# Moving 70 key, value and weight loads from ScalarE's DMA queue to SyncE's, beside the transposes

**Profiler page.** How to read it: one execution, slowest core, us unless ns; L and a number is a source line. 1 busy time by engine, 2 the same in 40 slices (tenths; PEclk the granted TensorE clock), 3 DMA queues, 4 the chain that set the end, 5 groups by cost and what they waited for, 6 DMA issues and landing times.

```text
span 1046.7 us, 18642 instructions
## 1 busy us (share of the span) xinstructions
PE 999.7 (96%) x7262; PEld 552.8 (53%) x7262; DVE 643.9 (62%) x1109; ACT 652.1 (62%) x739; POOL 645.0 (62%) x348
## 2 busy tenths in 40 slices
PE   8999999999999999999899999999999999978887
PEld 4555444444554555555555555555555565545543
DVE  6989948754215555655566555665655665657657
ACT  5786535432123778767578766678866677676754
POOL 4477778433000588766678866668866667678661
PEclk9999999999999999999999999999999999999999
DMA  9986664752322999999999999999999999999995
GB/s 337 254 308 213 195 220 131 171 101 43 85 61 86 201 234 216 218 216 178 201 187 203 226 214 186 197 203 208 206 236 199 186 195 189 173 201 176 181 175 158
DMA packets 521179, 198.04 MB, mean 189 GB/s; under 512 B 485876, under 2 KB 503988, under 8 KB 521092
## 3 DMA queue, kind: packets, MB, share of 16 engines
q1 hardware_dynamic: 508932, 175.52, 83.8%
q10 hardware_dynamic: 12160, 21.34, 7.2%
HBM read 59.24 MB, written 13.63 MB: 70 GB/s over the span
## 4 chain that ended last, share of the span: by engine, by line
PE 74%; DMA 9%; SPq 4%; DVE 4%; POOL 4%; ACT 2%; issue 2%; DVEq 0%; POOLq 0%; ACTq 0%
PE ps L575 34%; PE ps L832 11%; PE ps L791 10%; PE ps L855 9%; DMA region_o<-region_y 6%; PE ps L857 5%; SPq L542 2%; PE ps L811 2%; POOL region_y L1826 1%; SPq L548 1%; DVE p_max L1661 1%; PE ps L597 1%; ACT p L1310 1%; DMA ln_t<-stage 1%; POOL x_res L1826 1%
## 5 line engine op out<-in xcount | busy, mean ns | idle before, releaser
L1826 POOL TENSOR_TENSOR region_y<-p,region_b 128x1536 f16<-128x1536 f32 x128 | 397.1, 3103 | 256.3 <-ACT region_b L1029 227.1
L1310 ACT ACTIVATE p<-ps,p_max 128x1536 f32<-128x1536 f32 x128 | 196.9, 1538 | 134.2 <-DVE p_max L1661 134.0
L1661 DVE TENSOR_REDUCE p_max<-ps 128x1 f32<-128x1536 f32 x128 | 224.7, 1755 | 72.6 <-PE ps L811 41.5
L855 PE MATMUL ps<-region_q,region_c 128*128 128x192 f16 x1536 | 207.7, 246 | 13.5 <-DMA region_o<-region_y 9.0
L1029 ACT ACTIVATE region_b<-p 128x1536 f16<-128x1536 f32 x128 | 189.7, 1482 | 49.2 <-DMA region_c<-region_b 41.1
L857 PE MATMUL ps<-region_q,region_o 128*128 128x96 f16 x1536 | 202.3, 206 | 0.0
L832 PE MATMUL ps<-region_q,region_c 128*128 128x512 f16 x768 | 186.6, 379 | 3.8 <-DMA region_q<-region_q 2.7
L855 PEld LDWEIGHTS ps<-region_q,region_c 128*128 128x128 f16 x1536 | 150.2, 98 | 38.3 <-issue 20.2
L857 PEld LDWEIGHTS ps<-region_q,region_o 128*128 128x128 f16 x1536 | 150.3, 98 | 10.9
L575 PE MATMUL ps<-region_w,region_q 128*128 128x512 f16 x576 | 137.3, 384 | 3.0 <-issue 1.9
L791 PE MATMUL ps<-ln_t,region_w 128*128 128x512 f16 x576 | 131.5, 379 | 0.0
(11 more groups left out here) (163 smaller groups left out, 1208.9 us busy)
## 6 DMA issues: line engine op xcount, KB each, us to landing
stage<-ctx_in SPq DMA_DIRECT2D x16, 512.0 KB, 4.9
stage<-ctx_t_in SPq DMA_DIRECT2D x15, 512.0 KB, 8.7
stage<-wo_in ACTq DMA_DIRECT2D x16, 384.0 KB, 4.3
k_scratch<-region_o SPq DMA_DIRECT2D x12, 384.0 KB, 6.7
stage<-wq_in ACTq DMA_DIRECT2D x12, 384.0 KB, 3.9
x_res<-x_in SPq DMA_DIRECT2D x8, 512.0 KB, 8.8
stage<-ft_in SPq DMA_DIRECT2D x8, 512.0 KB, 5.1
stage<-wb_in SPq DMA_DIRECT2D x8, 512.0 KB, 5.3
```

The source lines that it names most:

```text
L855: nc.tensor.matmul(bank(6, VW), pt_hi[:, m % PT, i, :], v_head[:, b, i, :], start=i == 0, stop=False, skip_group_check=True)
L1310: nc.scalar.activation(p32[:, m % 2, :], rows, ACT.Exp, bias=p_max[:, m % 4:m % 4 + 1], accum_out=den[:, m % 4:m % 4 + 1]).then_inc(e32_ok, 1)
L1661: nc.vector.reduce_max(p_max[:, m % 4:m % 4 + 1], rows, axis=AX, negate=True).then_inc(max_ok, 1)
L1826: return nc.gpsimd.tensor_tensor(out, a, b, op)
```

**Starting point.**

| what | before |
|---|---|
| device time, median of 3 runs | 1048.31 us (1047.0 to 1048.55) |
| profiled execution | 1048.55 us, span 1046.7 us |
| granted clock, mean | 0.996 |
| PE busy | 999.7 us (96%) |
| ACT, DVE, POOL busy | 652.1, 643.9, 645.0 us (62% each) |
| DMA queue q1 (SyncE) | 508932 packets, 175.52 MB, 83.8% of 16 engines' span |
| DMA queue q10 (ScalarE) | 12160 packets, 21.34 MB, 7.2% |

**Computes.**

```python
hidden = concat([context, latents], axis=1)               # 1536 rows
q = (latents @ Wq.T).reshape(b, 512, 16, 96)
k = (hidden @ Wk.T).reshape(b, 1536, 4, 96)
v = (hidden @ Wv.T).reshape(b, 1536, 4, 96)
scores = einsum('bkgqd,bksd->bkgqs', q, k) / sqrt(96)
attn = softmax(scores)                                    # float32
out = einsum('bkgqs,bksd->bkgqd', attn, v)
x = x + tanh(g) * (out @ Wo.T)
```

**Modification.** All loads of keys, values and weights that ScalarE issued in the attention stage are issued by SyncE instead, in the same units, after both transposes of the unit. Their waits move with them, in a slightly different form: for the keys SyncE waits at piece 0 for the scores of the stage before, and it no longer waits for pv_ok for the values. Sources, destinations, sizes and number stay: per stage 5 loads of keys and 1 of values (7 stages), and in all 12 of query and 16 of output weights.

```diff
-        def issue_keys(engine, t, piece):
-            ...
-        def issue_values(engine, t):
-            ...
@@ sync
+            def load_wq(g, s):
+                sp.wait_ge(w_split, wo_n(g - 1) + s + 1 if g else 0)
+                ring(s, pair(s, QG), wq_d[g * P:(g + 1) * P, 2 * s:2 * s + 2, :])
+
+            def load_wo(g, s):
+                sp.wait_ge(w_split, wq_n(g) + s + 1 if g else W_E + s + 1)
+                dst = stage[:, s, 0:NJ * 256].rearrange("p (j n) -> p j n", j=NJ)
+                ring(s, dst, wo_d[g * P:(g + 1) * P, :, s * 256:(s + 1) * 256])
+
             def load_k(t, piece):
-                issue_keys(sp, t, piece)
+                g, b = t // B, t % B
+                if piece == 0:
+                    src = k_dram[b, :, g * HD:(g + 1) * HD, :].rearrange("h d s -> d h s")
+                    sp.dma_start(k_head[0:HD, b, :, :], src).then_inc(k_ld[b], 16)
+                elif piece == 1:
+                    src = k_dram[b, HI, g * HD:g * HD + 2 * HP, :].rearrange("(n d) s -> d n s", n=2)
+                    sp.dma_start(k_head[HD:P, b, :, :], src).then_inc(k_ld[b], 16)
+                else:
+                    r = piece - 2
+                    src = k_dram[b, HI, g * HD + 2 * HP:(g + 1) * HD, r * 512:(r + 1) * 512]
+                    sp.dma_start(k_rest[HP * r:HP * (r + 1), b, :], src).then_inc(k_ld[b], 16)
+
+            def load_v(t):
+                g, b = t // B, t % B
+                src = v_dram[b, g, :, :, :].rearrange("p s w -> p (s w)")
+                sp.dma_start(v_head[:, b, :, :].rearrange("p s w -> p (s w)"), src).then_inc(v_ld[b], 16)
@@ sync, at the end of unit m = (t, u)
+                piece = KV_LOAD.get(u)
+                if piece is not None and t < TS - 1:
+                    if piece == 0 and t > 0:
+                        sp.wait_ge(sc_ready, UPS * t)
+                    if piece < 3:
+                        load_k(t + 1, piece)
+                    elif piece == 3:
+                        load_k(t + 1, 3)
+                        load_k(t + 1, 4)
+                    else:
+                        if t == 0:
+                            sp.wait_ge(v4_st, 48)
+                        load_v(t + 1)
+                if t % 2 == 0 and u in WQ_LOAD and t < TS - 2:
+                    load_wq(t // 2 + 1, WQ_LOAD[u])
+                if t == 0 and u in WO_LOAD:
+                    load_wo(0, WO_LOAD[u])
+                if t % 2 == 1 and u in WO_LOAD and t < TS - 1:
+                    load_wo(t // 2 + 1, WO_LOAD[u])
@@ scalar
-            def load_wq(g, s):
-                act.wait_ge(w_split, wo_n(g - 1) + s + 1)
-                act.dma_start(stage[:, s, 0:2 * QG].rearrange("p (c n) -> p c n", c=2),
-                              wq_d[g * P:(g + 1) * P, 2 * s:2 * s + 2, :]).then_inc(ld[s], 16)
-
-            def load_wo(g, s):
-                act.wait_ge(w_split, wq_n(g) + s + 1 if g else W_E + s + 1)
-                dst = stage[:, s, 0:NJ * 256].rearrange("p (j n) -> p j n", j=NJ)
-                act.dma_start(dst, wo_d[g * P:(g + 1) * P, :, s * 256:(s + 1) * 256]).then_inc(ld[s], 16)
@@ scalar, at the end of unit m = (t, u)
-                piece = KV_LOAD.get(u)
-                if piece is not None and t < TS - 1:
-                    if piece < 4:
-                        act.wait_ge(sc_ready, max(UPS * t, 1))
-                        if t == 0:
-                            act.wait_ge(k4_st, 64)
-                        for k in range(piece, piece + 1 + piece // 3):
-                            issue_keys(act, t + 1, k)
-                    else:
-                        act.wait_ge(pv_ok, max(UPS * t, 1))
-                        if t == 0:
-                            act.wait_ge(v4_st, 48)
-                        issue_values(act, t + 1)
-                if t % 2 == 0 and u in WQ_LOAD and t < TS - 2:
-                    load_wq(t // 2 + 1, WQ_LOAD[u])
-                if (t == 0 or t % 2 == 1) and u in WO_LOAD and t < TS - 1:
-                    load_wo((t + 1) // 2, WO_LOAD[u])
```

More of the change, by code:

```diff
@@ L330, in use @@
             return 16 * (m // r + 1)
-        def issue_keys(engine, t, piece):
[L334 to L340, removed]
-            else:
-                r = piece - 2
-                src = k_dram[b, HI, g * HD + 2 * HP:(g + 1) * HD, r * 512:(r + 1) * 512]
-                engine.dma_start(k_rest[HP * r:HP * (r + 1), b, :], src).then_inc(k_ld[b], 16)
-        def issue_values(engine, t):
-            g, b = t // B, t % B
-            src = v_dram[b, g, :, :, :].rearrange("p s w -> p (s w)")
-            engine.dma_start(v_head[:, b, :, :].rearrange("p s w -> p (s w)"), src).then_inc(v_ld[b], 16)
         block = ctx.enter_context(nc.Block())
@@ L493, in _ @@
             sp.wait_ge(v4_st, 16)
-            issue_values(sp, 0)
+            load_v(0)
             ring(0, stage[:, 0, 0:NC * NE], rw_d, w_split, W_WQ0 + 1)
```

**After the run.** Slower: a run takes 0.62% more time than it did.

| | before | after |
|---|---|---|
| median, 20 runs each | 1048.26 us | 1055.52 us |
| ratio of the two | | 1.0062, 95% interval 1.0048 to 1.0077 |
| profiled execution | 1048.55 us | 1052.36 us |
| mean granted clock, mean over runs | 0.994 (23 runs of a later series) | 0.990 (21 runs) |

The change makes the kernel slower by about 6.5 us (0.0062 x 1048.3); the two medians differ by 7.3 us. One of the 20 runs of after took 5673 us and is left out of the ratio and the clock; the other 19 lie between 1052.8 and 1058.9 us. The profiled execution of after is faster than all of these, so its trace shows a part of the loss.

A forecast was written before the change was run, and what follows sets the result against it. The prediction took TensorE to bound the attention stage, with the DMA side close behind. From 1048.3 us it added 6 us of TensorE waits and took off 1 us, giving 1053 us, range 1044 to 1070.

The forecast's parts named there:

- little to win: Attention stage: TensorE busy 78.7 and 79.5 of 80 us; its waits on the transposes of p total only 9.0 us.
- ScalarE's time given back: ScalarE's queue: about 0.35 us an issue, 25 us in all, worth about nothing since it idles 123.2 us for p_max.
- room for 25 to 63 us of issues: SyncE's stream: its 68.7 + 56.3 us of transpose waits leave room for 70 issues of 0.35 to 0.9 us, though not everywhere.
- the transposes waiting in the shared queue behind whole loads: SyncE's queue: 1 to 3 us of delay for transposes behind each of 14 large loads, less behind 28 weight loads.
- a sixth to a fifth gets through: TensorE: buffers and lag absorb most of about 35 us of transpose delay; the rest makes it wait about 6 us more.
- -1 us back: About 1 us regained from ScalarE and from transposes that no longer share engines while they run.
- The rival: DMA queues: transposes speed up without interleaved large packets, TensorE's 9.0 us of waits halve, about 1044 us; faster: chance 0.25.

**Why the prediction was right in time and partly wrong in cause.**

**The main cause.** The kernel got slower by about 6.5 us (1.0062, interval 1.0048 to 1.0077) mainly because SyncE's instruction stream, which has to issue two transposes every 5 us or so, now also issues 70 loads, which takes it 54.5 us. With all loads left on ScalarE's queue and 70 DMAs of a single row of 16 bytes added to SyncE, the kernel took 1053.0 us against 1048.7 (1.0044, 1.0028 to 1.0061). So 42.0 us of issue time, with nearly no bytes or packets, costs 4.6 us, some 70% of the whole (intervals 2.9 to 6.4 of 5.0 to 8.1 us).

**Predicted: little to win, since TensorE was at 98 to 99% of its stretches, with the DMA side close behind at a share of 1.09 to 1.14.** The two stretches cited show 1.10 both. The step held for the direction, but TensorE's busy share was no floor. With the loads cut to slivers the kernel took 1033.4 us against 1048.0. What bounds this stage as well is how fast the transposes come back: ScalarE's wait for them was 41.1 us before and 2.5 us with the cut loads.

**Predicted: ScalarE's time given back is worth about nothing.** Nothing contradicts it. Its wait for p_max fell from 123.2 to 107.9 us while that for the transposes rose from 41.1 to 61.4: it lost its slack to SyncE.

**Predicted: SyncE has 125 us of waits for its two transposes, room for 25 to 63 us of issues.** This is the step that failed. The issue time was rightly sized (54.5 us), the room wasn't there. The rows of waits that gave 125 us count time in which SyncE was still issuing. By its timeline, between the first and the last transpose of p, SyncE before the change issued for 590 of 671 us, and paused for 55 us ahead of those two transposes. After it, SyncE issues for 624 of 677 us, and in runs of units it doesn't pause at all. So the transposes were issued later: 2.90 us after p_hi was ready, against 1.73, and 1.60 us after p_lo, against 0.93.

**Predicted: the loss comes from the transposes waiting in the shared queue behind whole loads, 1 to 3 us each.** The size was right and the reading wrong: this delay isn't new. After the change the two transposes of p issued next after a load of 576 KB took 6.01 and 5.57 us to land, against 4.6 and 4.5 us where nearly all such loads were cut to slivers. Before the change, with the load on ScalarE's own queue, they took 6.68 and 5.64 us, and the one already on its way 6.53 (4.36 after). Over all units the means from issue to landing fell, from 5.05 to 4.73 us and from 4.93 to 4.62 us. So two queues didn't spare the transposes.

The Trainium skill, in "DMA: Bandwidth & Descriptors", section "Issuing engines are not separate DMA queues", says that DMAs issued from several engines run on the same 16 DMA engines and interleave, and that starting them from several engines only saves the sequencer's issue time. The traces agree: the DMA share was 1.10 with one queue and with two in the two stretches compared, and the saved issue time is what the change gave away. The same section calls that time usually small beside the DMA itself. Here it was 0.78 us an issue, beside 4.0 us from issue to landing for a weight load, and mattered because it stood in the stream that feeds the pipeline.

**Predicted: a sixth to a fifth gets through, +6 us, -1 us back: 1053 us.** Measured about +6.5 us, so the sum was near, but by luck: its term of 6 us stood for the shared queue, and the cost came from SyncE's issue time, which it had put at nothing. In the trace TensorE's own wait for p_lo rose only from 9.0 to 11.4 us. The waits that grew most are ScalarE's and GpSimd's for the transposes (41.1 to 61.4 and 28.2 to 49.2 us), and TensorE's clock fell too. After a wait of 3.6 us that ended at 388 us it had a granted clock of 0.60 from 390 to 395 us and finished 22 matmuls where the kernel before finished 41. Over all runs the mean granted clock fell from 0.994 to 0.990. But the kernel with the one-row DMAs lost its 4.6 us at an unchanged 0.994, so the clock isn't needed for the main part.

**The rival: transposes move faster without a second queue, 1044 us.** Its first half came true in the 0.3 us between issue and landing; the later issue outweighed it, and TensorE's waits rose from 9.0 to 11.4 us in place of shrinking by half.

**What makes the delay cost time.** With the loads cut to slivers, the same issues on SyncE put off p_hi's transpose by 0.77 us, but the kernel rose by only 1.3 us (1033.4 to 1034.7). ScalarE's wait for that transpose was then 6.9 us, and 61.4 us with full loads, where little slack is left. So the bytes matter by how full they keep the DMA engines, from either queue.

**Left open.** The 1.9 us between 4.6 and 6.5 us isn't settled. The real loads take longer to issue than the one-row DMAs (54.5 against 42.0 us; in proportion 6.0 us), the clock is lower, and the intervals overlap. No run holds SyncE's issue time and moves the bytes alone, so a small part may still be the shared queue. That the moment of a load within its unit is worth something is shown for one case: with the loads between SyncE's two transposes the kernel took 1060.4 us. A later issue from ScalarE without a wait of its own wasn't tried.

**What to carry to other kernels.**

Before moving a DMA to another engine's stream, look in its timeline at what that stream does between its issues, and at whether it has pauses where the DMA would stand; summed rows of waits don't answer this (125 us by the rows, 55 us of pauses by the timeline). A stream that issues transposes for a cycle of 5 us is a bottleneck of its own: even DMAs that move next to nothing cost time there, and the place within the cycle can cost more than the move (1060 us with the loads ahead of p_lo's transpose, 1055 us behind it). A run that takes the bytes out takes the pressure out as well; to price an issue, keep the load and add empty issues.

**What the runs showed of the hardware.**

- Issuing one load took 0.42 us of ScalarE's stream in the mean, but 0.78 us of SyncE's, where transposes stood around it. A DMA of one row of 16 bytes still took 0.59 us there.
- Small packets were dear with the DMA engines as full as here (a share of 1.08 to 1.15 in the two stretches): 70 DMAs of 256 rows of 16 bytes (4 KB each) made the kernel about 11 us slower than 70 of one row (1065.8 and 1053.0 us, 1.0152 and 1.0044 of the kernel before), with only 16 us more issue time.
- A load of 576 KB slowed the DMA transposes beside it whichever queue it was on: the next two took 6.7 and 5.6 us to land with the load on the other queue, 6.0 and 5.6 us with it on their own, and 4.6 and 4.5 us where nearly all such loads were cut to slivers.
- A TensorE said to be busy 98 to 99% of a stretch still left 15 us to be had, by taking 18.5 MB from the DMA engines.
